# A transformer block on eight cores: scores and maxima from 32-bit operands to 16-bit operands in two parts

## The chip, the cores and the metric

The kernel runs on the 8 cores of one Trainium2 chip, one program per core, with no traffic between the cores. Each core computes 256 of the 2048 rows of the output, and gets the whole input with its own rows first. The metric is the device time of the slowest core in microseconds (us): 234.73 is the median of three runs (234.72 to 234.93).

A core has TensorE (matmuls; PE in the rows, and PEld for its weight loads), VectorE (DVE), ScalarE (ACT), GpSimd (POOL), and SyncE (SP), which here only issues DMAs. Each engine runs its own list of instructions in order; semaphores tie the lists together.

## The reference

All in float32, for x of 2048 x 128:

```python
x = x + 0.5 * ffn(layernorm(x))     # silu(x wg) * (x wu) wd, hidden 384
x = x + attention(layernorm(x))     # 16 heads of 64
x = x + 0.5 * ffn(layernorm(x))
# attention(z):
q = z @ wq @ fcq_w + fcq_b; k = z @ wk @ fck_w + fck_b; v = z @ wv @ fcv_w + fcv_b
out = softmax(q k^T / 8) v          # per head
return out @ fco_w + fco_b
```

The weights are drawn so large that scores are large too; the softmax needs the row's maximum taken off, and scores need more than one 16-bit part.

## The kernel before

**Folding.** Keys of all heads have the common factor z @ wk, 64 wide. The kernel keeps one K (64 x 2048) and folds each pair of heads' weights into a matrix MH, so that a step "qp" makes the queries of two heads (one block of 512 columns) from TQ = (z @ wq) and a row of ones. There are 8 blocks. The bias of the keys adds a constant per query, "c", which only the shift sees.

**Scores.** A score tile (128 keys x 512 queries) is two matmuls into one bank, lines 1233 and 1234: KK against QQ, and K1 against QL. KK holds the rounded keys in rows 0 to 63 and what the rounding left in rows 64 to 127; QQ holds the rounded queries twice; K1 holds the rounded keys and two rows of ones; QL what rounding left of the queries, and in rows 64 and 65 minus the shift in two parts. The format of all four is a 32-bit one (F32R).

**Maxima.** The shift of a query is near its largest score. "M" steps (line 1048) multiply 128 queries (every second column of QQ, as weights) with 512 keys, and VectorE reduces the bank to one column (line 833). In the attention loop some maxima come as pairs of half-height matmuls (line 1056: KK's upper rows and K_below's lower rows). 16 maxima make one block's shift; `shift_stage` on VectorE (lines 790 to 815) makes it in 6 small linked operations, and SP moves it into QL by four DMAs (line 464).

**The loop.** A step is two key tiles of a block, 64 steps in all. ScalarE takes the exponential of a step's scores twice: into Ph as 16-bit (line 702) and into Pf (the tile `work`) as 32-bit (line 712); GpSimd subtracts the two into Pl (line 540). TensorE multiplies Ph (line 1278) and Pl (line 1302) with the values, and both with ones for the row sums (line 1305). Steps alternate between two pairs of score banks, S. The list of TensorE is written out in double cycles of four steps (lines 1328 to 1350): scores t, scores t+1, two high products, scores t+2, product, scores t+3, product, then the low products and sums of four steps, with maxima of the next block in between (`units_behind`). Every second double cycle has an "out" job, which multiplies the sum of a finished block with the folded output weights (line 1262), and VectorE adds it to X (line 914) after the row sums came back by four DMAs (lines 474 and 939). A job's bank is free when VectorE has used it; there are two.

**The opening.** Lists written out by hand (`TENSOR_BEFORE`, `SCALAR_BEFORE`, `VECTOR_BEFORE`, lines 89 to 111) give each engine's order until the loop: layer norm, first feed-forward (T0, H0, D0), second norm (T1), folding (fqT, fkT, wvT, MH), keys and values (K, V), queries, first maxima. A step that needs a PSUM bank takes the next of four in turn (`bank_and_use`, line 128), and waits until the step four places earlier in that list has been emptied.

Of the kernel before, what the change touches and what calls it, by code (L numbers as in the profile page):

```python
# [29 lines left out]
T_RANGE = 32768.0  # L30

# [34 lines left out]
SHIFT_STAGES = 6  # L66
# [11 lines left out]
def maxima(block, first, last):  # L78
# [12 lines left out]
    "H0 4", "wvT 0", "T0 2", "H0 5", "D0 0", "H0 6", "H0 7", "T0 3", "H0 8", "fkT 0", "wvS 0", "D0 1", "H0 9",  # L91
    "H0 10", "MH 0", "H0 11", "T1 0", "D0 2", "TQ 0", "V 0", "K 0", "qp 0", "D0 3", "MH 1", "T1 1", *maxima(0, 0, 2),
# [14 lines left out]
    "biases 0", "H0 4", "wvT 0", "T0 2", "H0 5", "D0 0", "H0 6", "H0 7", "ln1 0", "T0 3", "H0 8", "D0 1", "H0 9",  # L107
    "ln1 1", "H0 10", "D0 2", "H0 11", "ln1 2", "qp 0", "V 0", "K 0", "D0 3", "ln1 3", *maxima(0, 0, 3), "K 1",
# [10 lines left out]
           "rewarm", "xb", "shift")  # L119
# [114 lines left out]
def build(nc, z, wq, wk, wv, fcq_w, fcq_b, fck_w, fck_b, fcv_w, fcv_b, fco_w, fco_b, w_gate, w_up, w_down,  # L234
          out):
    ctx = ExitStack()
    with ctx:
# [11 lines left out]
        K_below = sb("K_below", [P, SEQ], F32R)  # L249
# [52 lines left out]
        aback = sb("aback", [P, 1])  # L302
        GG = sb("GG", [P, HEADS * EMBED])
# [4 lines left out]
        KK = sb("KK", [P, SEQ], F32R)  # L308
        K1 = sb("K1", [P, SEQ], F32R)
# [7 lines left out]
        shift = sb("shift", [P, TPB, 2])  # L317
        shift_parts = sb("shift_parts", [P, 2, TPB])
# [25 lines left out]
        deq_ready = sem("deq_ready")  # L344
        stats_ready, factors_ready = sem("stats_ready"), sem("factors_ready")
# [18 lines left out]
        shift_chain = sem("shift_chain")  # L364
# [68 lines left out]
        def _(sp):  # L433
# [973 lines left out]
```

## Time and profile before

| | us |
|---|---|
| median of 3 runs | 234.73 |
| the profiled execution | 235.57 |
| its span on the slowest core (first to last instruction) | 233.4 |
| busy: TensorE, ScalarE, GpSimd, VectorE | 223.2, 175.3, 164.5, 155.5 |

The profile is of one execution on the slowest core. Line numbers (L1233) are those of the kernel. Matmuls are pipelined: a matmul's duration in the group rows contains its way through the array, and the distance from one to the next is read from the chain of waits. That chain goes back from the last instruction, at each step to what released it.

### The profile page before, as it was taken

What the parts mean: (1) busy time and instruction counts of PE and PEld (TensorE: products, weight loads), DVE (VectorE), ACT (ScalarE), POOL (GpSimd) and SP (SyncE); (2) the same over time, 40 slices, a digit from 0 to 9 for tenths busy, and PEclk for the clock granted to TensorE, in tenths of its full rate; (3) what the DMA queues carried; (4) which work ended last, traced back from release to release, by engine and by line L of the source; (5) the groups of instructions that cost most, each with busy time, mean ns of one, the idle gap of its engine ahead of it and who ended that gap; (6) DMA issues with size and microseconds to landing.
All of it is one profiled execution on the core that took longest, in us unless ns stands there. A gap on an engine that the chain in (4) does not pass through costs nothing.

```text
span 233.4 us, 4368 instructions; the slowest of 8 cores (231.4 to 233.4 us)
## 1 busy us (share of the span) xinstructions
PE 223.2 (96%) x1538; PEld 142.3 (61%) x1538; DVE 155.5 (67%) x373; ACT 175.3 (75%) x252; POOL 164.5 (70%) x128
## 2 busy tenths in 40 slices
PE   7899999999999999999999999999999999999972
PEld 7757678677664656557555665655656564545662
DVE  0699786998686577748747865875776575535442
ACT  2489999877895978688497857959777797997320
POOL 6346752817799789897968969888896986776010
PEclk9999999999999999999999999999999999999999
DMA  5870003253100000000000000000000000000000
GB/s 140 208 185 1 1 3 67 55 120 83 40 3 0 0 3 1 1 3 2 1 3 0 1 5 0 1 5 0 0 3 1 0 1 3 1 2 3 0 0 25
DMA packets 15240, 5.67 MB, mean 24 GB/s; under 512 B 9241, under 2 KB 14514, under 8 KB 15218
## 3 DMA queue, kind: packets, MB, share of 16 engines
q1 hardware_dynamic: 14274, 4.79, 10.5%
q10 hardware_dynamic: 944, 0.59, 1.0%
q8 instruction: 13, 0.21, 0.4%
q14 instruction: 9, 0.07, 0.1%
HBM read 3.09 MB, written 0.13 MB: 14 GB/s over the span
## 4 chain that ended last, share of the span: by engine, by line
PE 87%; DVE 4%; DMA 2%; ACT 2%; issue 2%; POOL 1%; POOLq 0%; ACTq 0%; DVEq 0%
PE banks L1233 14%; PE banks L1234 12%; PE banks L1302 12%; PE banks L1278 11%; PE banks L1048 9%; PE banks L1056 5%; PE banks L1041 5%; PE banks L1121 3%; PE banks L1262 3%; PE banks L1020 3%; DMA X<-in_z 2%; PE banks L1145 2%; PE banks L1157 2%; PE banks L1173 1%; PE banks L1200 1%
## 5 line engine op out<-in xcount | busy, mean ns | idle before, releaser
L540 POOL TENSOR_TENSOR Pl<-work,Ph 128x1024 f16<-128x1024 f32 (+1 forms) x63 | 126.3, 2029 | 23.1 <-ACT work L712 22.8
L833 DVE TENSOR_REDUCE pm<-banks 128x1 f32<-128x512 f32 x128 | 84.9, 687 | 38.1 <-PE banks L1056 23.4
L702 ACT ACTIVATE Ph<-banks 128x1024 f16<-128x1024 f32 x64 | 66.3, 1036 | 25.6 <-PE banks L1234 25.4
L712 ACT ACTIVATE work<-banks 128x1024 f32<-128x1024 f32 x63 | 65.6, 1041 | 0.6 <-POOL Pl L540 0.5
L1233 PE MATMUL banks<-QQ,KK 128*128 128x512 f32 x128 | 54.7, 428 | 1.1 <-DVE QL L898 0.5
L1234 PE MATMUL banks<-QL,K 66*128 66x512 f32 x128 | 50.8, 397 | 0.0
L1278 PE MATMUL banks<-Ph,TT 128*128 128x512 f16 x128 | 38.1, 384 | 0.0
L1048 PE MATMUL banks<-KK,QQ 128*128 128x512 f32 x80 | 36.7, 476 | 0.0
L1233 PEld LDWEIGHTS banks<-QQ,KK 128*128 128x128 f32 x128 | 24.2, 189 | 12.8 <-issue 5.4
L1302 PE MATMUL banks<-Pl,TT 128*32 128x512 f16 x256 | 31.0, 381 | 0.0
L1305 PE MATMUL banks<-Pl,ones 128*32 128x512 f16 x128 | 30.9, 381 | 0.0
L1305 PE MATMUL banks<-Ph,ones 128*32 128x512 f16 x128 | 30.9, 381 | 0.0
L1234 PEld LDWEIGHTS banks<-QL,K 66*128 66x128 f32 x128 | 24.3, 190 | 4.1
L1302 PEld LDWEIGHTS banks<-Pl,TT 128*32 128x32 f16 x256 | 11.2, 96 | 15.3 <-issue 5.0
L1048 PEld LDWEIGHTS banks<-KK,QQ 128*128 128x128 f32 x80 | 15.4, 196 | 7.8 <-issue 1.6
L1278 PEld LDWEIGHTS banks<-Ph,TT 128*128 128x128 f16 x128 | 7.8, 98 | 16.9 <-issue 13.9
L953 DVE TENSOR_TENSOR Pl<-work,Ph 128x512 f16<-128x512 f32 x11 | 9.8, 894 | 8.7 <-ACT work L712 7.5
L1312 PE MATMUL banks<-ident 128*128 128x128 f32 x90 | 13.7, 311 | 1.5 <-POOL ident L492 1.5
L1312 PEld LDWEIGHTS banks<-ident 128*128 128x128 f32 x90 | 12.7, 223 | 2.0 <-POOL ident L492 1.5
L1056 PE MATMUL banks<-K_below,QQ 64*128 64x512 f32 x24 | 12.1, 503 | 0.3 <-DVE pm L833 0.3
L1056 PE MATMUL banks<-KK,QQ 64*128 64x512 f32 x24 | 12.2, 508 | 0.0
L516 POOL TENSOR_SCALAR var_eps<-meanvar 128x4 f32<-128x4 f32 (+1 forms) x9 | 2.0, 227 | 14.3 <-DVE meanvar L759 13.9
(146 smaller groups left out, 309.0 us busy)
## 6 DMA issues: line engine op xcount, KB each, us to landing
X<-in_z SPq DMA_DIRECT2D x4, 256.0 KB, 7.2
QQ<-QQ SPq DMA_DIRECT2D x16, 64.0 KB, 2.0
fo_u<-in_fco_w SPq DMA_DIRECT2D x1, 512.0 KB
K<-KK SPq DMA_DIRECT2D x4, 128.0 KB, 2.3
K_below<-KK SPq DMA_DIRECT2D x4, 128.0 KB, 2.3
QL<-shift_parts SPq DMA_DIRECT2D x28, 1.0 KB, 2.0
moved_sums<-fo_u SPq DMA_DIRECT2D x28, 1.0 KB, 2.0
fq<-in_fcq_w SPq DMA_DIRECT2D x1, 256.0 KB, 4.1
```

The costliest lines, as they stand in the source:

```text
L540: nc.gpsimd.tensor_tensor(Pl[:, t % RING, part], Pf[:, t % 2, part], Ph[:, t % RING, part], ALU.subtract).then_inc(lo_ready, 1)
L702: nc.scalar.activation(Ph[:, t % RING, :].rearrange("p (k q) -> p k q", k=KPS), scores, ACT.Exp)
L712: nc.scalar.activation(Pf[:, t % 2, :].rearrange("p (k q) -> p k q", k=KPS), scores, ACT.Exp).then_inc(exp_done, 1)
L833: return nc.vector.reduce_max(pm[:, block_ % 2, tile, chunk:chunk + 1], full, AXX)
L1048: return nc.tensor.matmul(full, every(QQ, QB * block_ + first_of(tile)), KK[:, tokens(chunk)], start=True, stop=True)
L1056: return nc.tensor.matmul(full, every(QQ, QB * block_ + first_of(tile))[half(a), :], keys[half(a), tokens(chunk)], start=True, stop=True)
L1233: nc.tensor.matmul(S[t % 2][:, k, :], KK[:, keys], QQ[:, tokens(g)], start=True, stop=False)
L1234: last = nc.tensor.matmul(S[t % 2][:, k, :], K1[0:SCORE_ROWS, keys], QL[0:SCORE_ROWS, tokens(g)], start=False, stop=True)
L1278: nc.tensor.matmul(UB, TT[:, KPS * js + k, :, :].rearrange("p a d -> p (a d)"), Ph[:, s % RING, QB * k:QB * (k + 1)], start=js == 0 and k ...
L1302: nc.tensor.matmul(UB[rows, :], TT[:, KPS * js + k, 0, rows], lo, start=False, stop=final, skip_group_check=True)
L1305: last = nc.tensor.matmul(SUMB[32 * n:32 * (n + 1), :], ones16[:, :], part, start=first, stop=final)
L1312: nc.tensor.matmul(bank[:, 0:P], ident[:, :], ident[:, :], start=True, stop=True)
```

## The change

KK, QQ, K1, QL, K_below and the parts of the shift become 16-bit floats (F16). So that they fit the range of that format, keys are multiplied with one factor and queries with another; both come from a bound that the chip works out of the weights. ScalarE's exponentials undo the product of the two factors with a scale that is read from a tile.

Three steps are new. "tallest" (VectorE) takes the largest absolute values along the rows of wq, wk, fck_w and the transposed fcq_w with its bias. "ranges" turns these four columns into rows on TensorE, and VectorE reduces and combines them into two factors and the product of their inverses. "scales" spreads the three numbers over 128 partitions with a matmul; VectorE copies them, scales wk and fills the row of ones of TQ. The keys come from the scaled wk, and TQ and the key biases are scaled as ScalarE copies them. The shift has 5 stages in place of 6, and for block 0 a copy of it in 32-bit (first_shift) for the transposes of "nm".

The core of the diff, with the places where it repeats itself left out:

```diff
-SHIFT_STAGES = 6
+SHIFT_STAGES = 5
 TENSOR_BEFORE
-    "H0 4", "wvT 0", "T0 2", "H0 5", "D0 0", "H0 6", "H0 7", "T0 3", "H0 8", "fkT 0", "wvS 0", "D0 1", "H0 9",
-    "H0 10", "MH 0", "H0 11", "T1 0", "D0 2", "TQ 0", "V 0", "K 0", "qp 0", "D0 3", "MH 1", "T1 1", *maxima(0, 0, 2),
+    "H0 4", "wvT 0", "T0 2", "H0 5", "D0 0", "H0 6", "H0 7", "ranges 0", "T0 3", "H0 8", "fkT 0", "wvS 0", "D0 1", "H0 9",
+    "H0 10", "scales 0", "MH 0", "H0 11", "T1 0", "D0 2", "TQ 0", "V 0", "K 0", "qp 0", "D0 3", "MH 1", "T1 1", *maxima(0, 0, 2),
 VECTOR_BEFORE
-    "biases 0", "H0 4", "wvT 0", "T0 2", "H0 5", "D0 0", "H0 6", "H0 7", "ln1 0", "T0 3", "H0 8", "D0 1", "H0 9",
-    "ln1 1", "H0 10", "D0 2", "H0 11", "ln1 2", "qp 0", "V 0", "K 0", "D0 3", "ln1 3", *maxima(0, 0, 3), "K 1",
+    "biases 0", "H0 4", "wvT 0", "T0 2", "H0 5", "D0 0", "tallest 0", "H0 6", "H0 7", "ln1 0", "T0 3", "H0 8", "ranges 0", "D0 1", "H0 9",
+    "ln1 1", "H0 10", "scales 0", "D0 2", "H0 11", "ln1 2", "qp 0", "V 0", "K 0", "D0 3", "ln1 3", *maxima(0, 0, 3), "K 1",
...
-        K_below = sb("K_below", [P, SEQ], F32R)
+        K_below = sb("K_below", [P, SEQ], F16)
-        QQ = sb("QQ", [P, BLOCKS * QB], F32R)
-        QL = sb("QL", [P, BLOCKS * QB], F32R)
+        QQ = sb("QQ", [P, BLOCKS * QB], F16)
+        QL = sb("QL", [P, BLOCKS * QB], F16)
...
@@ ScalarE
                 elif what == "TQ":
+                    act.wait_ge(scales_ready, 1)
+                    nc.scalar.activation(TQ[0:DK, :]..., ACT.Copy,
+                                         scale=scales[0:DK, 1:2]).then_inc(free_of(what, i), 1)
...
                     nc.scalar.activation(MH[:, own, :], full[:, :, 0:P], ACT.Copy, scale=DK ** -0.5)
-                    nc.scalar.copy(key_bias[:, own, :], full[:, :, P:HEAD_COLUMNS]).then_inc(free_of(what, i), 1)
+                    act.wait_ge(scales_ready, 1)
+                    nc.scalar.activation(key_bias[:, own, :], full[:, :, P:HEAD_COLUMNS], ACT.Copy,
+                                         scale=scales[0:DK + 1, 0:1]).then_inc(free_of(what, i), 1)
...
-                nc.scalar.activation(Ph[:, t % RING, :].rearrange("p (k q) -> p k q", k=KPS), scores, ACT.Exp)
+                nc.scalar.activation(Ph[:, t % RING, :].rearrange("p (k q) -> p k q", k=KPS), scores, ACT.Exp, scale=scales[:, 2:3])
...
                 nc.scalar.activation(Pf[:, t % 2, :].rearrange("p (k q) -> p k q", k=KPS), scores,
-                                     ACT.Exp).then_inc(exp_done, 1)
+                                     ACT.Exp, scale=scales[:, 2:3]).then_inc(exp_done, 1)
@@ VectorE
+                elif what == "tallest":
+                    dve.wait_ge(fill_ready, 1)
+                    dve.wait_ge(watt_in, 16 * 4)
+                    nc.vector.tensor_reduce(tallest[:, 0:2], w_in[:, 0:2, :], AXX, ALU.max, apply_absolute_value=True)
+                    dve.wait_ge(fc_in["fkT"], 16)
+                    nc.vector.tensor_reduce(tallest[0:DK, 2:3], fk[:, :], AXX, ALU.max, apply_absolute_value=True)
+                    wait_emptied(dve, "fqT", 0)
+                    wait_emptied(dve, "biases", 0)
+                    nc.vector.tensor_reduce(tallest[:, 3:4], fqT[:, :, :].rearrange("p c d -> p (c d)"), AXX, ALU.max,
+                                            apply_absolute_value=True).then_inc(tallest_ready, 1)
+                elif what == "ranges":
+                    full = take(dve, what, i)[0:1, :].rearrange("o (n p) -> o n p", p=P)
+                    link(nc.vector.tensor_reduce(bounds[:, :], full, AXX, ALU.max))
...
+                    nc.vector.reciprocal(scale_row[:, 0:2], ranges[:, :]).then_inc(free_of(what, i), 1)
+                elif what == "scales":
+                    nc.vector.tensor_copy(scales[:, :], take(dve, what, i)[:, 0:3]).then_inc(free_of(what, i), 1)
+                    wait_emptied(dve, what, i)
+                    nc.vector.tensor_scalar(wk_scaled[:, :], w_in[:, 1, :], scales[:, 0:1], None, ALU.mult)
+                    nc.vector.tensor_copy(TQ[DK:DK + 1, :], scales[DK:DK + 1, 1:2].to_broadcast([1, OWN])
+                                          ).then_inc(scales_ready, 1)
@@ TensorE
+                elif what == "ranges":
+                    pe.wait_ge(tallest_ready, 1)
+                    for n in range(4):
+                        last = transpose(full[0:1, P * n:P * (n + 1)], tallest[:, n:n + 1])
+                elif what == "scales":
+                    wait_emptied(pe, "ranges", 0)
+                    pe.wait_ge(const_ready, 5)
+                    last = nc.tensor.matmul(full[:, 0:3], ones[0:1, :], scale_row[:, :], start=True, stop=True)
...
                 elif what == "K":
                     wait_emptied(pe, "T1", i)
-                    pe.wait_ge(watt_in, 16 * 4)
-                    last = nc.tensor.matmul(full[0:DK, :], w_in[:, 1, :], X1T[:, own], start=True,
+                    pe.wait_ge(scales_ready, 1)
+                    last = nc.tensor.matmul(full[0:DK, :], wk_scaled[:, :], X1T[:, own], start=True,
```

In "ranges", six small operations follow the reduction, each linked to the one before, with one more beside them. The score matmuls themselves, and the order of everything in the loop, are the same lines as before.

## Rows read from the trace of the kernel before

**Rows 1.** Part 4 of the page: the chain that ended last, by engine.
```profile
PE 87%; DVE 4%; DMA 2%; ACT 2%; issue 2%; POOL 1%; POOLq 0%; ACTq 0%; DVEq 0%
```
**Rows 2.** Busy time in stretches: stretch, length, PE, PEld, DVE, ACT, POOL (x), clock, DMA.
```profile
41.00:52.40 11.40, 11.40 (x57) 7.78 (x55) 11.19 (x23) 8.89 (x24) 6.01 (x8) 1.00 0.39 87
...
74.95:184.58 109.63, 109.63 (x749) 64.67 (x748) 74.62 (x156) 85.95 (x94) 93.66 (x46) 1.00 0.03 2
...
222.00:225.00 3.00, 1.70 (x16) 1.54 (x16) 1.60 (x8) 0.00 (x0) 0.94 (x2) 1.00 0.00 0
```
**Rows 3.** Groups by line and shape: busy us, mean ns of one | idle before, releaser.
```profile
L540 POOL TENSOR_TENSOR Pl<-work,Ph 128x1024 f16<-128x1024 f32 x52 | 109.8, 2139 | 17.6 <-ACT work L712 17.5
L833 DVE TENSOR_REDUCE pm<-banks 128x1 f32<-128x512 f32 x128 | 84.9, 687 | 38.1 <-PE banks L1056 23.4 <-PE banks L1048 14.0
...
L712 ACT ACTIVATE work<-banks 128x1024 f32<-128x1024 f32 x63 | 65.6, 1041 | 0.6 <-POOL Pl L540 0.5
...
L1233 PEld LDWEIGHTS banks<-QQ,KK 128*128 128x128 f32 x128 | 24.2, 189 | 12.8 <-issue 5.4 <-ACT work L712 3.4 <-DMA QL<-shift_parts 0.2
...
L1048 PEld LDWEIGHTS banks<-KK,QQ 128*128 128x128 f32 x80 | 15.4, 196 | 7.8 <-issue 1.6 <-DVE pm L833 1.0
...
L1278 PEld LDWEIGHTS banks<-Ph,TT 128*128 128x128 f16 x128 | 7.8, 98 | 16.9 <-issue 13.9 <-ACT work L712 1.9
...
L689 ACT ACTIVATE GG<-banks,aback 128x512 f32<-128x512 f32 x4 | 2.5, 684 | 0.5 <-PE banks L1200 0.5
...
L641 ACT COPY X1T<-banks 128x512 f32<-128x512 f32 x4 | 2.3, 587 | 0.8 <-PE banks L1020 0.8
...
L869 DVE TENSOR_REDUCE amax<-banks 128x1 f32<-128x128 f32 x1 | 0.3, 280 | 0.0
```
**Rows 4.** The chain through two double cycles, output one first: start us, us, what.
```profile
124.86 0.44 PE banks L1233
...
132.48 0.63 PE banks L1056 x2
...
135.38 0.43 PE banks L1233
...
136.04 0.23 PE banks L1233
...
142.49 0.33 PE banks L1302 x2
...
144.34 0.44 PE banks L1056 x2
144.78 0.43 PE banks L1233
```
**Rows 5.** Timeline of the same stretch, other engines: start us, us, instruction [idle before].
```profile
126.94 2.46 SPq L474 DMA_DIRECT2D moved_sums<-fo_u  x4
...
130.87 0.17 DVE L939 TENSOR_REDUCE qsum<-moved_sums 128x4 f32<-128x8 f32 x1 [0.18 <-DMA moved_sums<-fo_u]
...
131.29 1.25 DVE L914 SCALAR_TENSOR_TENSOR X<-banks,rsum,X 128x128 f32<-128x128 f32 x4
...
136.54 1.02 ACT L702 ACTIVATE Ph<-banks 128x1024 f16<-128x1024 f32 x1 [2.54 <-PE banks L1234]
...
139.27 1.05 ACT L712 ACTIVATE work<-banks 128x1024 f32<-128x1024 f32 x1
```
**Rows 6.** The chain in the opening: D0 1, then H0 9 and H0 10.
```profile
26.26 1.45 PE banks L1121 x24
27.71 1.73 PE banks L1041 x8
```
**Rows 7.** Timeline of VectorE in the opening: linked operations, D0 0, ln1 0's statistics.
```profile
20.39 0.16 DVE L871 RECIPROCAL arec<-asafe 128x1 f32<-128x1 f32 x1
20.59 0.15 DVE L872 TENSOR_SCALAR aback<-asafe 128x1 f32<-128x1 f32 x1
...
22.57 0.69 DVE L864 SCALAR_TENSOR_TENSOR X<-banks,X 128x512 f32<-128x512 f32 x1 [0.19 <-PE banks L1121]
...
25.30 0.86 DVE L756 BATCH_NORM_STATS2 stats<-X 128x6 f32<-128x128 f32 x4
```

More of the change, by code:

```diff
@@ L30 @@
 T_RANGE = 32768.0
+K_RANGE = 512.0
+Q_RANGE = 32768.0
+SHIFT_UNIT = 32768.0
+SMALLEST = 1e-9
 OWN = SEQ // CORES
@@ L118 @@
 NO_BANK = ("norm0", "norm1", "norm2", "ln0", "ln1", "ln2", "H0", "H2", "HP0", "bv_fo", "scores", "warm",
-           "rewarm", "xb", "shift")
+           "rewarm", "xb", "shift", "tallest")
 LAST_HIDDEN, FIRST_SCORES = TENSOR_BEFORE.index(("H0", NTB * HC - 1)), TENSOR_BEFORE.index(("scores", 0))
@@ L302, in build @@
         aback = sb("aback", [P, 1])
+        tallest = sb("tallest", [P, 4])
+        bounds = sb("bounds", [1, 4])
+        query_terms = sb("query_terms", [1, 2])
+        ranges, scale_row = sb("ranges", [1, 2]), sb("scale_row", [1, 3])
+        scales = sb("scales", [P, 3])
+        wk_scaled = sb("wk_scaled", [P, DK])
         GG = sb("GG", [P, HEADS * EMBED])
         bout = sb("bout", [P, EMBED])
-        KK = sb("KK", [P, SEQ], F32R)
-        K1 = sb("K1", [P, SEQ], F32R)
+        KK = sb("KK", [P, SEQ], F16)
+        K1 = sb("K1", [P, SEQ], F16)
         TT = sb("TT", [P, TILES, 2, DK], F16)
@@ L494, in _ @@
             fill(nc.gpsimd.memset(minus_half[:, :], -0.5), 3)
-            fill(nc.gpsimd.memset(K1[DK:SCORE_ROWS, :].bitcast(F32), 1.0), 4)
+            fill(nc.gpsimd.memset(K1[DK:SCORE_ROWS, :], SHIFT_UNIT), 4)
             fill(nc.gpsimd.memset(ones[:, :], 1.0), 5)
@@ L648, in around @@
                 elif what == "TQ":
-                    nc.scalar.copy(TQ[0:DK, :].rearrange("k (p u) -> k u p", u=OWN_TILES), take(
-                        act, what, i)[0:DK, 0:OWN].rearrange("k (u p) -> k u p", u=OWN_TILES)).then_inc(free_of(what, i), 1)
+                    act.wait_ge(scales_ready, 1)
+                    nc.scalar.activation(TQ[0:DK, :].rearrange("k (p u) -> k u p", u=OWN_TILES), take(
+                        act, what, i)[0:DK, 0:OWN].rearrange("k (u p) -> k u p", u=OWN_TILES), ACT.Copy,
+                                         scale=scales[0:DK, 1:2]).then_inc(free_of(what, i), 1)
                 elif what == "fkT":
@@ L709, in probabilities @@
                         nc.scalar.activation(Pf[:, t % 2, QB * k:QB * (k + 1)], scores[:, k, :],
[L710 removed]
+                                             ACT.Exp, scale=scales[:, 2:3]).then_inc(exp_done, 1)
                     return
                 nc.scalar.activation(Pf[:, t % 2, :].rearrange("p (k q) -> p k q", k=KPS), scores,
[L713 removed]
+                                     ACT.Exp, scale=scales[:, 2:3]).then_inc(exp_done, 1)
             def copy_products(g):
@@ L824, in left_by_rounding @@
                 elif what == "K":
-                    to, full, hi = KK[DK:P, own], full[0:DK, :], KK[0:DK, own].bitcast(F32)
+                    to, full, hi = KK[DK:P, own], full[0:DK, :], KK[0:DK, own]
                 else:
@@ L959, in copy_sums @@
                 nc.vector.tensor_copy(sums, SUMB[DK:P, :]).then_inc(sums_copied, 1)
-            nc.vector.memset(TQ[DK:DK + 1, :], 1.0).then_inc(fill_ready, 1)
+            nc.vector.memset(tallest[:, :], 0.0).then_inc(fill_ready, 1)
             for what, i in VECTOR_BEFORE:
```

55 lines of the change are left out of this document (32 added, 23 removed).

## The prediction

> **What bounds the kernel now.** I read the chain of waits first, then busy time by stretches, the groups by shape, the chain and the timeline of one block of the attention loop, and last the opening stretch. TensorE holds 87% of the chain [rows 1]. From 74.95 to 184.58 us, eleven double cycles of the attention loop (four steps each), it is busy without a gap, at a granted clock of 1.00, while ScalarE has 85.95 us of work and GpSimd 93.66 of 109.63 [rows 2]. So the format counts where TensorE pays for it. The group rows give the price of the format: a weight load of the 32-bit operands takes 189 ns, of a 16-bit one 98 [rows 3]. In the chain a 32-bit score matmul takes 0.23 us, and 0.43 where its load is exposed, behind the paired maxima; the 16-bit product behind such a pair takes 0.33 in all [rows 4], and eight 16-bit matmuls of the opening take 1.73 us, 0.216 each [rows 6]. After the change I take 0.216 for a score or maximum, 0.32 with an exposed load.
>
> **The loop, part by part.** I put time 0 where the pair of maxima ahead of a double cycle's first scores ends. Double cycles alternate: plain (no "out" job) and output (with it).
>
> *A plain one*, 135.38 to 144.78, lasts 9.40 us [rows 4]. TensorE's own sum falls: first scores 0.43 to 0.32; the other 15 scores and 4 single maxima 0.235 to 0.216 (-0.36); eight high products 0.225 to 0.216 (-0.07); two pairs 0.43 to 0.32 (-0.22); together -0.76, to 8.64.
>
> But the exponentials now read their scale from a [128,1] tile. A ScalarE copy of 128x512 out of PSUM takes 587 ns; the same size with a scale from a tile takes 684, 97 more [rows 3]. 127 exponentials of 1024 columns (1041 ns now [rows 3], one started each 0.91 us: three starts from 136.54 to 139.27 [rows 5]) become 1.13 us long at a period of 1.00. That the period grows with the duration is a choice; the other case is a rival.
>
> Where this bites: the fourth scores of a double cycle reuse the bank that the second step's second exponential empties. Now it begins at 139.27 and ends at 140.32, 4.94 after 0 [rows 5], and TensorE's chain passes that place without a wait. After the change the first four scores end at 0.32 + 3 x 0.216 = 0.97, ScalarE starts at 1.00, and the exponential ends at 1.00 + 3 x 1.00 + 1.13 = 5.13. TensorE would be there at 0.97 + 0.22 + 0.86 + 0.43 + 0.22 + 0.43 + 0.22 + 0.86 + 0.22 + 0.43 = 4.86. With 0.06 us for the semaphore and 0.10 for the load, the scores go at 5.29: a stall of 0.43. The rest (0.86 scores, 0.43 products, 0.32 pair, 1.86 low products, 0.32 pair) ends at 9.10: -0.30, not -0.76.
>
> *An output one*, 124.86 to 135.38, lasts 10.52 [rows 4]. The second half of its first pair waits until VectorE has added the out job. VectorE cannot begin that earlier: the row sums travel by four DMAs issued from 126.94 on, arrive for the reduction at 130.87, and the adds run 131.29 to 132.54 [rows 5], 7.68 after 0. None of this is touched. The half then goes at 7.68 + 0.06 + 0.10 + 0.22 = 8.06 where it now ends at 133.11 - 124.86 = 8.25 [rows 4]; 1.86 and 0.32 follow: 10.24, that is -0.28. The ScalarE stall is covered here by the out job's 0.93.
>
> Six plain and five output ones: 6 x 9.10 + 5 x 10.24 = 105.8 against 109.63 [rows 2]: **-3.8**. The first double cycle, bound by ScalarE at its start and by VectorE's shift chain at its end, gains by one shift stage less (0.20, the step from one linked small operation to the next [rows 7]), two loads and a few matmuls: **-0.6**. After 184.58 ScalarE binds with ten steps of longer exponentials, and TensorE's shorter scores between them just outweigh that: **-0.5** (estimate by the same prices). GpSimd's remainders stay 2.14 us each [rows 3], 8.5 per double cycle, under 9.10.
>
> **The opening.** Three steps are added to VectorE's list, and one of them is in TensorE's way. The banks of the set-up steps rotate by four: the fourth bank user after "ranges" is "D0 1", so that D0 1 may not start before VectorE has emptied ranges. On VectorE these now come in a row from D0 0's store (22.57 [rows 7], next start 23.18): tallest, H0 6, H0 7, ln1 0, T0 3, H0 8, ranges. A reduction of 128 columns takes 280 ns, of 512 columns 687 [rows 3]; so 1024 take 1.23 and 520 take 0.70. Tallest, four maxima in three instructions, is 0.28 + 1.23 + 0.70 less 0.09 of overlap each: 1.95. H0 6, H0 7, T0 3 and H0 8 are about 0.60 each, ln1 0 is 1.24 (0.86 of statistics [rows 7] and the aggregates). Ranges is one reduction of 512 (0.69) and a chain of six small operations at 0.20 with one more beside it: 1.85. The sum is 23.18 + 1.95 + 2.40 + 1.24 + 1.85 = 30.6. D0 1 now starts at 26.26 [rows 6]: 4.3 us later, with some 2.8 us of it idle on TensorE. "scales" then adds a matmul (0.2) and 0.65 us on VectorE, and ScalarE's MH 0 and TQ 0 wait for it; but T1 0, D0 2 and H0 11 are behind D0 1 anyway, and scales ends about when ScalarE comes to MH 0, near 36.7. Queued behind MH 0 are H0 11's gate and the table load, which I find no later than the rest. From 41.0 to 52.4 VectorE is busy 11.19 of 11.40 [rows 2], so the delay cannot be worked off there, nor do TensorE's shorter maxima help: **+4.3**. Bounds: +2 if VectorE's slack takes in half of it, +6 if scales comes late as well. The seven maxima after 52.4 and the first scores lose exposed loads: **-0.6**. Halved QQ and K moves, the 16-bit memset and the extra copy in "shift 0" (one stage less there) lie beside this work: nothing, at most 0.2 either way. The shift moves stay four issues behind VectorE, ahead of the sums on SP's queue: nothing.
>
> Sum: 4.3 - 0.6 - 0.6 - 3.8 - 0.5 = -1.2. The profiled execution, 235.57 us with 233.4 of span, becomes 234.4; the median shown, 0.84 lower, becomes **233.5**.
>
> The page "ScalarE: Activation LUTs", section "What ACT_TABLE_LOAD costs", of the Trainium skill has each [128,1] operand add about 93 ns and the overlap of neighbours stay; the trace's 97 agrees, on a copy, and by this rule the sum is the one above, while without it the first rival holds.
>
> **The rivals.**
> (1) The tile scale lengthens an exponential but not its period (hidden under the one before). The stall in plain cycles falls from 0.43 to 0.05, with what the first and last cycles wait for ScalarE: some 3.2 us less, 230.3. For it: exponentials start 0.91 apart though each takes 1.04, so start-up is partly hidden. Against: nothing shows that the hidden part grows. 12%.
> (2) On the other side: slower. Maxima take every second query as weights. In 32 bits this strided load takes 196 ns, as long as the plain one, and the only 16-bit loads of the trace are contiguous [rows 3]. If a strided 16-bit load still takes 0.19, the two pairs of each double cycle keep 0.10 each: +2.2 over eleven, with the first cycle and the late maxima of the opening +2.8 in all, 236.3. It decides the sign from 0.05 us more per load on. 12%. The Trainium skill's page "TensorE: Matmul & The Clock Gate", section "Weight-path perf modes — Fast Weight Load (FWL) and DoubleRow", gives every 128-column load that isn't fp32 the fast read, strided ones too; by that the sum stays and this rival is out, but no run shows it yet.
> (3) The opening costs more: scales late as well, or TensorE's clock falls to its lower level in its wait of 2.8 us. The trace never shows less than 1.00, not even where TensorE is busy 1.70 of 3.00 us [rows 2]. At half clock D0 1 and the two hidden steps behind it (1.45 + 1.73 [rows 6]) would double, +3.2: 236.7; with scales late, 235.2. 14%.
> (4) The opening costs 2 less, VectorE's gaps taking in part of the delay: 231.5. 12%.
> (5) The change doesn't do what it says: a 16-bit score streams no faster than a 32-bit one. Then each cycle keeps only the loads; in plain cycles ScalarE binds anyway, so under 1 us goes: 234.4. It is in the forecast's own range.
>
> **How the numbers follow.** The forecast has 50%, with an own range of 232.3 to 234.9. From (1) to (2) the range is 230.3 to 236.3; half of (3) and the far ends lie outside. About 0.2% (0.47 us) is what a measurement of this kernel can tell from no change. Faster: (1), (4) and some three quarters of the forecast, 60%. Same: the forecast's upper part and a little of (3), 16%. Slower: (2), most of (3), 24%.
>
> **What would show it.** Exponentials of 1.13 us starting 1.00 apart; weight loads of scores and maxima near 98 ns; a wait of TensorE on ScalarE ahead of the fourth scores of plain double cycles (9.1 long), and output ones near 10.2; D0 1 starting near 30.6 with TensorE idle before it, the first scores some 3.7 us later than 60.57. Strided loads near 190, an exponential period of 0.91, or a D0 1 near 28 would make the number wrong.

## The result, and the profile after

The changed kernel takes 247.50 us (median of 4 runs, 247.18 to 248.05) against 234.72 for the kernel before: a ratio of 1.0548 with a 95% interval of 1.0525 to 1.057. The forecast was 233.5 with a range of 230.3 to 236.3. The profiled execution has a span of 245.2 us where the kernel before had 233.4. One of the ten runs of ranges_late below, 260.61 us, fell into a slower state, with a lower granted clock on four cores: its ratio leaves that run out, and the median without it would be 233.56 instead of 233.66.

One number splits the loss in two: when ScalarE starts the first exponential (its first row in ScalarE's timeline), and how long the program runs from there.

| kernel | first exponential | from there to the end |
|---|---|---|
| before | 61.79 | 171.6 |
| changed | 70.69 | 174.5 |
| difference | +8.9 | +2.9 |
| forecast | +3.7 | -4.9 |

So both halves were misjudged, the opening by 5.2 us and the loop by 7.8. The page of the changed kernel (made from a core with a span of 245.1 us; its views below are of the slowest core) shows a first sign of it, in its row of TensorE's granted clock (40 slices of 6.1 us) and its chain of waits:

```profile
PEclk9999959999999959999999999999999999999999
...
PE 56%; DVE 17%; ACT 9%; issue 8%; DMA 4%; SPq 4%; POOLq 0%; POOL 0%; DVEq 0%; ACTq 0%
```

VectorE holds 17% of the chain where it held 4% [rows 1], and the clock row has two dips, in the sixth and the fifteenth slice. The kernel before has none.

The groups by line and shape (busy us, mean ns of one | idle before) show what the format did, and four rows that answer to nothing in the kernel before:

```profile
L718 ACT ACTIVATE Ph<-banks,scales 128x1024 f16<-128x1024 f32 x64 | 72.2, 1128 | 23.7 <-PE banks L1290 23.6
L1289 PEld LDWEIGHTS banks<-QQ,KK 128*128 128x128 f16 x128 | 12.7, 99 | 26.7 <-ACT work L728 9.1 <-issue 5.3 <-DMA QL<-shift_parts 3.7
L1095 PEld LDWEIGHTS banks<-KK,QQ 128*128 128x128 f16 x80 | 8.1, 103 | 14.4 <-DVE pm L847 6.2 <-issue 2.8
L827 DVE SCALAR_TENSOR_TENSOR shift_parts<-shift,shift_parts 128x4 f16<-128x4 f32 x8 | 11.6, 1446 | 0.1
L825 DVE TENSOR_SCALAR shift_parts<-shift 128x4 f16<-128x4 f32 x8 | 3.8, 480 | 0.3
L911 DVE TENSOR_TENSOR ranges<-query_terms 1x1 f32<-1x1 f32 x1 | 1.1, 1076 | 0.0
L909 DVE SCALAR_TENSOR_TENSOR query_terms<-bounds 1x1 f32<-1x1 f32 x1 | 1.1, 1056 | 0.0
```

The weight loads fell from 189 and 196 ns [rows 3] to 99, and 103 for the strided ones; the exponentials rose from 1.04 to 1.13 us. That is as forecast. But L827, an operation on 128x4 numbers, takes 1.45 us on average, and L909 and L911, on a single number each, take over 1 us. The forecast had operations of this size at 0.20.

**The opening.** The chain of waits from the step ranges to D0 1 and H0 9, H0 10 (start us, us, what):

```profile
29.78 0.99 DVE query_terms L909
...
30.80 1.09 DVE ranges L911
...
31.91 0.15 DVE scale_row L912
...
32.19 2.74 PE banks L1168 x24
34.93 3.30 PE banks L1088 x8
```

GpSimd's timeline in the same stretch (two operations, merged):

```profile
29.61 2.26 POOL L543 TENSOR_TENSOR work<-Ph,work 128x512 f16<-128x512 f32 x2
```

By their own rows L909 and L911 take 1.06 and 1.08 us, and they end 0.01 us after the first and the second of GpSimd's two L543 operations. L912, of the same kind as L911 but after GpSimd has finished, takes 0.15. TensorE stands still from 27.91 to 32.19, and what follows takes twice its time: D0 1 2.74 us instead of 1.45, H0 9 and H0 10 3.30 instead of 1.73 [rows 6].

**The first double cycle.** From the timeline (start us, us, instruction, idle before it):

```profile
79.21 6.29 POOL L552 TENSOR_TENSOR Pl<-work,Ph 128x1024 f16<-128x1024 f32 x3
...
82.05 1.41 DVE L825 TENSOR_SCALAR shift_parts<-shift 128x4 f16<-128x4 f32 x1
83.49 2.04 DVE L827 SCALAR_TENSOR_TENSOR shift_parts<-shift,shift_parts 128x4 f16<-128x4 f32 x1
...
86.18 0.60 PE L1103 MATMUL banks<-K_below,QQ 64*128 64x512 f16 x1 [3.33 <-DVE pm L847]
```

Two small operations sit out two of GpSimd's remainders, 3.4 us; the maxima queue behind them on VectorE, and TensorE waits 3.33 us for a bank. Busy time by stretches for both places (stretch, length, PE, PEld, DVE, ACT, POOL, granted clock, DMA):

```profile
31.00:32.00 1.00, 0.00 (x0) 0.00 (x0) 0.97 (x3) 0.00 (x0) 0.87 (x1) 0.58 0.00 0
32.00:38.00 6.00, 5.81 (x32) 3.57 (x32) 2.15 (x8) 2.18 (x7) 0.00 (x0) 0.50 0.00 0
...
84.00:86.00 2.00, 0.00 (x0) 0.00 (x0) 2.00 (x2) 0.00 (x0) 1.51 (x1) 0.94 0.00 0
86.00:92.00 6.00, 5.82 (x14) 2.06 (x15) 2.80 (x5) 3.34 (x4) 1.16 (x1) 0.50 0.05 0
```

In both places the granted clock goes to 0.50, its lower level of 1.2 GHz, before the idle time has ended, and stays there for the next 6 us of work. So there are three suspects: small operations of VectorE that wait for GpSimd (theory A), the bank of D0 1 (theory B), the longer exponentials (theory C); and the clock on top of the waits.

### The profile page after: what moved, and what is told of

It reads as the page before. It is cut to its first block, busy times and chain, and to the rows that moved or that the text cites. A ratio compares the mean times of both kernels' runs of the same rounds, so it can differ in the third digit from the quotient of the medians.

```text
span 245.1 us, 4392 instructions; the slowest of 8 cores (243.0 to 245.2 us)
## 1 busy us (share of the span) xinstructions
PE 222.9 (91%) x1544; PEld 115.5 (47%) x1544; DVE 171.1 (70%) x380; ACT 185.8 (76%) x252; POOL 163.2 (67%) x128
## 4 chain that ended last, share of the span: by engine, by line
PE 56%; DVE 17%; ACT 9%; issue 8%; DMA 4%; SPq 4%; POOLq 0%; POOL 0%; DVEq 0%; ACTq 0%
PE banks L1358 9%; PE banks L1289 6%; DVE pm L847 6%; PE banks L1290 5%; PE banks L1334 5%; PE banks L1088 4%; ACT Ph L718 4%; PE banks L1103 4%; PE banks L1168 4%; PE banks L1368 4%; PE banks L1095 4%; DMA moved_sums<-fo_u 3%; ACT work L728 3%; SPq L486 3%; PE banks L1067 3%
## 5 line engine op out<-in xcount | busy, mean ns | idle before, releaser
L718 ACT ACTIVATE Ph<-banks,scales 128x1024 f16<-128x1024 f32 x64 | 72.2, 1128 | 23.7 <-PE banks L1290 23.6
L728 ACT ACTIVATE work<-banks,scales 128x1024 f32<-128x1024 f32 x63 | 71.3, 1131 | 0.6 <-POOL Pl L552 0.6
L1289 PE MATMUL banks<-QQ,KK 128*128 128x512 f16 x128 | 49.7, 389 | 4.2 <-ACT work L728 2.5
L1290 PE MATMUL banks<-QL,K 66*128 66x512 f16 x128 | 49.6, 388 | 0.0
L1095 PE MATMUL banks<-KK,QQ 128*128 128x512 f16 x80 | 29.9, 390 | 1.2 <-DVE pm L847 0.9
L1289 PEld LDWEIGHTS banks<-QQ,KK 128*128 128x128 f16 x128 | 12.7, 99 | 26.6 <-ACT work L728 9.3
L1290 PEld LDWEIGHTS banks<-QL,K 66*128 66x128 f16 x128 | 12.7, 99 | 10.7 <-issue 0.8
L1095 PEld LDWEIGHTS banks<-KK,QQ 128*128 128x128 f16 x80 | 8.1, 103 | 14.4 <-DVE pm L847 6.5
L620 ACT ACTIVATE sg<-banks 128x512 f32<-128x512 f32 (+1 forms) x15 | 8.3, 554 | 7.7 <-PE banks L1088 6.7
L1103 PE MATMUL banks<-K_below,QQ 64*128 64x512 f16 x24 | 9.5, 396 | 4.5 <-DVE pm L847 3.3
```

The costliest lines, as they stand in the source:

```text
L718: nc.scalar.activation(Ph[:, t % RING, :].rearrange("p (k q) -> p k q", k=KPS), scores, ACT.Exp, scale=scales[:, 2:3])
L728: nc.scalar.activation(Pf[:, t % 2, :].rearrange("p (k q) -> p k q", k=KPS), scores, ACT.Exp, scale=scales[:, 2:3]).then_inc(exp_done, 1)
L1095: return nc.tensor.matmul(full, every(QQ, QB * block_ + first_of(tile)), KK[:, tokens(chunk)], start=True, stop=True)
L1103: return nc.tensor.matmul(full, every(QQ, QB * block_ + first_of(tile))[half(a), :], keys[half(a), tokens(chunk)], start=True, stop=True)
L1289: nc.tensor.matmul(S[t % 2][:, k, :], KK[:, keys], QQ[:, tokens(g)], start=True, stop=False)
L1290: last = nc.tensor.matmul(S[t % 2][:, k, :], K1[0:SCORE_ROWS, keys], QL[0:SCORE_ROWS, tokens(g)], start=False, stop=True)
```

## The experiments

All times are medians of 4 to 10 runs, each compared with the kernel before on the same chip in the same session (medians 234.6 to 235.4). The last two columns come from the profiled execution, as in the table above. columns, opening and opening_warm change the changed kernel; both is the first two together; ranges_late builds on both; const_scale, nm_early and probe build on ranges_late, tallest_late on nm_early; old_two_inputs changes the kernel before. In the code shown the prefixes (`nc.vector.`, `ALU.`) and `link(...)` are left out, and `...` stands for lines left out.

| kernel | us | ratio to before, 95% interval | first exponential | from there to the end |
|---|---|---|---|---|
| columns | 240.01 | 1.0216 (1.0183 to 1.0248) | 70.85 | 167.3 |
| opening | 244.37 | 1.0397 (1.0362 to 1.0433) | 67.72 | 174.2 |
| both | 237.22 | 1.0091 (1.0056 to 1.0126) | 67.91 | 166.9 |
| ranges_late | 233.66 | 0.9933 (0.9912 to 0.9954) | 64.09 | 167.4 |
| opening_warm | 245.10 | 1.0456 (1.0392 to 1.0521) | 68.08 | 174.3 |
| const_scale | 230.78 | 0.9834 (0.9813 to 0.9855) | 63.15 | 165.8 |
| old_two_inputs | 241.28 | 1.0277 (1.0252 to 1.0301) | 61.59 | 177.1 |
| nm_early | 236.68 | 1.0077 (1.0050 to 1.0103) | 65.59 | 168.5 |
| tallest_late | 237.71 | 1.0123 (1.0095 to 1.0151) | 68.56 | 167.7 |

**columns**

```diff
-  done = tensor_scalar(shift_parts[:, 0, :], shift[:, :], 1.0 / SHIFT_UNIT, None, mult)
+  for q in range(TPB):
+      done = tensor_scalar(shift_parts[:, 0, q:q+1], shift[:, q:q+1], 1.0 / SHIFT_UNIT, None, mult)
...
-  done = scalar_tensor_tensor(shift_parts[:, 1, :], shift[:, :], 1.0 / SHIFT_UNIT, shift_parts[:, 0, :], mult, subtract)
+  for q in range(TPB):
+      done = tensor_scalar(shift_parts[:, 1, q:q+1], shift[:, q:q+1], 1.0 / SHIFT_UNIT,
+                           shift_parts[:, 0, q:q+1], mult, subtract)
```

> The last two shift stages are done column by column with one tensor operand each (8 operations of 128x1 in place of two of 128x4); result and all else as in the changed kernel. Theory A (VectorE's small operations with two SBUF tensors, or with a 16-bit result, wait until the running GpSimd operation ends, and the wait lets TensorE's granted clock fall): the stages stay under 0.2 us per operation, the 3.4 us in which TensorE stands still at 82.8 of the changed kernel shrink to under 1, the granted clock stays above 0.9 there, and the time falls from 247.5 by about 5 us, to 242.5 (241 to 244). Theory B (only the opening costs: D0 1 waits for a bank): within 0.7 us of 247.5. Theory C (the longer exponentials cost): within 0.7 us of 247.5.

Its timeline of VectorE in the first double cycle, with GpSimd busy from 73.12 to 85.68 without a gap, and its busy time in the stretch behind it:

```profile
82.22 0.34 DVE L826 TENSOR_SCALAR shift_parts<-shift 128x1 f16<-128x1 f32 x4
82.59 0.58 DVE L830 TENSOR_SCALAR shift_parts<-shift,shift_parts 128x1 f16<-128x1 f32 x4
```

```profile
86.00:92.00 6.00, 5.90 (x40) 2.31 (x41) 3.57 (x7) 6.00 (x7) 4.58 (x3) 1.00 0.01 0
```

Four times as many operations (eight for two) now take 0.92 us instead of 3.45, the wait of TensorE shrinks from 3.33 to 0.80, and the clock stays at 1.00. The time falls by 7.5 us, more than the 5 expected, and 240.01 lies outside the 241 to 244. By the starts of the exponentials that open each block of 8 steps, the first block goes from 23.46 to 18.38 us (-5.1), and all that follows loses another 2.2: in the changed kernel L827 takes 1.43 to 2.05 us in each of the later blocks too, which the expectation had left out. How much of the 5.1 is the wait and how much the lower clock behind it, no run tells apart. Theories B and C alone are out.

**opening**

```diff
-  scalar_tensor_tensor(query_terms[:, 1:2], bounds[:, 2:3], DK ** 0.5 / Q_RANGE, bounds[:, 3:4], mult, mult)
-  tensor_tensor(ranges[:, 1:2], query_terms[:, 0:1], query_terms[:, 1:2], mult)
-  tensor_tensor(scale_row[:, 2:3], ranges[:, 0:1], ranges[:, 1:2], mult)
+  tensor_scalar(query_terms[:, 1:2], bounds[:, 2:3], DK ** 0.5 / Q_RANGE, bounds[:, 3:4], mult, mult)
+  tensor_scalar(ranges[:, 1:2], query_terms[:, 0:1], query_terms[:, 1:2], None, mult)
+  tensor_scalar(scale_row[:, 2:3], ranges[:, 0:1], ranges[:, 1:2], None, mult)
```

> Of the changed kernel only the three 1x1 operations in the step ranges that take two SBUF tensors are turned into operations with one tensor and a scalar read from a 1x1 tile. Theory A: the two at 1.06 and 1.08 us take 0.15 each, the second matmuls of D0 1 start near 30.4 instead of 32.19; if the granted clock still falls to 0.50 in the shorter wait, the time falls by 1.6 to 2, to 245.7; if it doesn't fall, by about 5, to 242.5. Theory B (the bank alone): the same place of D0 1, as the bank stays taken until the chain ends, so 245.7 as well; it is told from A by the durations of the two operations. Theory C: no change, 247.5.

The same part of its chain, and the clock behind it:

```profile
29.65 0.13 DVE query_terms L909
...
29.80 0.21 DVE ranges L911
...
30.37 2.29 PE banks L1169 x24
```

```profile
31.00:32.00 1.00, 1.00 (x12) 1.00 (x10) 0.00 (x0) 0.00 (x0) 0.74 (x1) 0.50 0.00 0
```

The two operations take 0.13 and 0.21 us of the chain (0.19 and 0.20 by their own rows), though both start while a GpSimd operation runs. D0 1 starts at 30.37. The forecast had 30.6 for it: with the waits on GpSimd gone, its working of the bank holds to 0.2 us. TensorE still stands still for 2.59 us and the clock still falls. It comes back sooner, at 0.92 on average from 34 to 36, so the gain (3.0 us up to the first exponential, 3.1 in the medians) lies above the 1.8 of the wait itself, and the time 1.3 below the 245.7 expected for a clock that falls.

**both** is the two edits together.

> Both edits together: shift stages by columns, and one-tensor operations in the step ranges. Theory A: the two gains add up, 240.7 (237.5 if the granted clock doesn't fall in the opening), and what is left over the kernel before is the wait of D0 1 for its bank with the clock's fall behind it. Theory C: over 245.

The gains add up: 7.5 + 3.1 = 10.6 against the 10.3 measured. The 237.22 lies next to the 237.5 that was expected for a clock that stays up, but by luck: the clock does fall in the opening (0.7 in the sixth slice of its row), and the case that came true had 240.7. What made up for it is that both single gains were larger than expected. From the first exponential on it runs 166.9 us, 4.7 less than the kernel before. What is left of the loss lies ahead of it.

**ranges_late** is both, and in addition another place for ranges, scales and MH 0.

```diff
 TENSOR_BEFORE
-  "H0 7", "ranges 0", "T0 3", "H0 8", "fkT 0", "wvS 0", "D0 1", "H0 9", "H0 10", "scales 0", "MH 0", "H0 11", "T1 0", "D0 2",
+  "H0 7", "T0 3", "H0 8", "fkT 0", "wvS 0", "D0 1", "ranges 0", "H0 9", "H0 10", "H0 11", "T1 0", "scales 0", "MH 0", "D0 2",
 SCALAR_BEFORE
-  "H0 10", "T1 0", "MH 0", "H0 11", "TQ 0",
+  "H0 10", "T1 0", "H0 11", "MH 0", "TQ 0",
 VECTOR_BEFORE
-  "H0 8", "ranges 0", "D0 1", "H0 9",
+  "H0 8", "D0 1", "H0 9", "ranges 0",
```

> Both edits, and in addition the step ranges is put behind D0 1 on TensorE and behind H0 9 on VectorE, scales behind T1 0, MH 0 behind scales, so that the bank of D0 1 is again the one that D0 0 leaves free. Theory A with the bank: D0 1 starts near 26.5 as before, the granted clock stays at 1.00 up to the first scores, D0 3 comes at 37 (36 before, 45.2 after), the first scores at 62; with 11 double cycles 0.1 to 0.3 shorter each than before the time is 232 to 235. If the clock falls all the same, 238 to 240. Theory C (exponentials): the loop from the first scores on is longer than before, the time above 238 though the opening is mended.

The bank of D0 1 is free again when it is wanted, the longest idle time of TensorE in the opening is 0.70 us, but for 1.01 right ahead of the first scores, and the clock row has no dip:

```profile
PEclk9999999999999999999999999999999999999999
```

The first exponential comes 3.8 us earlier than in "both". This version beats both kernels: 0.9933 of the kernel before, with the whole interval below 1, and 13.8 us less than the changed one. The time is within the 232 to 235 expected; the opening is later than expected, with D0 1 at 27.27 (26.5), D0 3 at 38.69 (37) and the first scores at 63.02 (62). Its chain shows the loop as the forecast had described it, an output double cycle ending at 135.83 and a plain one behind it:

```profile
125.30 0.37 PE banks L1107 x2
...
135.51 0.32 PE banks L1107 x2
135.83 0.32 PE banks L1293
...
139.97 1.01 ACT work L728
...
141.03 0.39 PE banks L1293
...
144.67 0.37 PE banks L1107 x2
```

The output cycle lasts 10.16 us (125.67 to 135.83; forecast 10.24), the plain one 9.21 (135.83 to 145.04; forecast 9.10). In the plain one TensorE waits for ScalarE ahead of the fourth scores, which go 5.20 after the start (forecast 5.29).

**opening_warm**

```diff
+ if (what, i) == ("D0", 1):
+     keep_warm(give("scales", 0), 14)      # 14 matmuls of 128x128 into the bank that scales fills later
  full = give(what, i)
```

> The changed kernel with one addition: while TensorE waits for the bank of D0 1 it runs 14 matmuls of 128x128 on the identity into the bank that the step scales fills later; no wait is taken away and the two slow 1x1 operations stay. It sets the price of the clock's fall apart from the price of the wait. If the lower granted clock is what lengthens the work behind the wait: D0 1 starts at 32.2 as in the changed kernel, the granted clock stays at 1.00 from 31 to 38, D0 1 takes 1.45 us instead of 2.74, the first scores come near 66.4 instead of 69.6, and the time is 244.3 (243.5 to 245). If what is behind the wait is late for another reason (VectorE's and ScalarE's chains), the first scores stay within 0.7 us of 69.6 and the time at 247.5.

Its chain from the end of ranges on:

```profile
32.38 1.51 PE banks L1171 x24
33.89 1.73 PE banks L1089 x8
```

D0 1 waits as long as in the changed kernel, but with TensorE kept at work the clock stays at 1.00 and D0 1, H0 9 and H0 10 take their old times. The first exponential comes 2.6 us earlier, the time falls by 2.4 (2.2 by the ratios). That is the price of the clock in the opening, apart from the wait's; 3.2 had been expected, and 245.10 lies just outside the 243.5 to 245. That there is a gain is clear of noise (the intervals of the two ratios, 1.0392 to 1.0521 and 1.0525 to 1.057, do not meet), but its size in the medians is loose: the four runs go from 243.66 to 246.61.

**probe**

```diff
+ def probe(n):          # behind each maximum of the loop, eight kinds in turn; excerpt
+     if k == 0:   tensor_tensor(probe_32[:, to], probe_in[:, 0, :], probe_in[:, 1, :], add)
+     elif k == 1: tensor_scalar(probe_32[:, to], probe_in[:, 0, :], 0.5, None, mult)
...
+     elif k == 6: tensor_reduce(probe_32[:, to], probe_in[...] as "p q a", AXX, add)
+     else:        tensor_scalar(probe_16[:, 4*n:4*n+1], probe_in[:, 0, 0:1], 0.5, None, mult)
```

> The mended kernel (ranges_late) with one extra small VectorE operation behind each of the maxima of the loop, of eight kinds in turn, on tiles of their own that nobody reads: a sum of two 128x4 tensors, a product with a constant (32-bit and 16-bit result), a copy (32-bit, 16-bit), a product with a scalar from a tile, a reduction over pairs, and a product of one column with a 16-bit result. Only the durations are looked at. Theory A: the sum of two tensors has a median over 0.5 and a longest of about 2.1 us, ending with a GpSimd operation; the reduction, the single column and the product with a scalar from a tile stay under 0.25 in every instance; the 128x4 product with a constant and the copies are the open ones: in the changed kernel one in eight took 1.4. If the wait came from the 16-bit result, the 16-bit product, copy and single column wait and the sum of two tensors doesn't.

It ran once, in 270.11 us; only the durations and the clock of this run are used. The eight lines one by one (shortest/median/longest ns, first and last start, form):

```profile
L1023 DVE TENSOR_TENSOR probe<-probe_in x13: 151/1072/1642, 69.7 to 215.0; 128x4 f32<-128x4 f32 x13
L1025 DVE TENSOR_SCALAR probe<-probe_in x13: 153/1565/1834, 71.7 to 217.2; 128x4 f32<-128x4 f32 x13
L1027 DVE TENSOR_SCALAR probe<-probe_in x13: 152/153/1609, 73.8 to 219.3; 128x4 f16<-128x4 f32 x13
L1029 DVE COPY probe<-probe_in x13: 153/155/1618, 75.8 to 219.9; 128x4 f32<-128x4 f32 x13
L1031 DVE COPY probe<-probe_in x13: 152/1628/2018, 78.0 to 221.4; 128x4 f16<-128x4 f16 x13
L1033 DVE TENSOR_SCALAR probe<-probe_in x13: 215/1260/2003, 80.5 to 223.6; 128x4 f32<-128x4 f32 x13
L1035 DVE TENSOR_REDUCE probe<-probe_in x12: 145/147/152, 82.7 to 213.0; 128x4 f32<-128x8 f32 x12
L1037 DVE TENSOR_SCALAR probe<-probe_in x12: 140/145/147, 83.3 to 213.7; 128x1 f16<-128x1 f32 x12
```

Set against GpSimd's instructions: of the first six kinds, 42 of 78 start while a GpSimd operation runs. Of these, 41 end 0.02 to 0.03 us after that operation; one, which started 0.08 us before its end, took its usual 0.15. Every one that starts in a gap takes 0.15 to 0.22. The different medians of L1025 and L1027 only say how often each met a running operation. The reduction and the single column started beside a running one 8 and 10 times and never waited. So theory A was too narrow, and one of its expectations missed (the product with a scalar from a tile was to stay under 0.25, and took up to 2.00): it is not only two tensors. Sums, products and copies of four columns all wait, with a 32-bit result as with a 16-bit one; reductions don't, and neither do single columns with one tensor operand. With two tensor operands even one number waited (L909 and L911 of the changed kernel).

The Trainium skill states the mechanism, on the page "SBUF — State Buffer", section "Who interferes with whom": a VectorE instruction that reads two tensors from SBUF (against a GpSimd one that reads SBUF), or a copy, cast or tensor_scalar in a mode that uses two ports, needs the port pair that GpSimd works through, whoever comes first has it for its whole instruction, and a reduction never contends. The trace agrees: small operations that come second end 0.01 to 0.03 us after GpSimd's, and no reduction of the probe waited. That the lock holds both ways is seen in the kernel before, where VectorE and GpSimd share a remainder near the end: VectorE's part, L953 (128x512, two tensors), takes 0.69 us, but 1.53 and 1.66 where GpSimd was first, and GpSimd's part takes 1.67 instead of 1.16 to 1.18 where L953 started 0.04 us before it. The forecast had not weighed this lock.

**old_two_inputs**

```diff
-  done = total(tops[:, g, :, 2], tops[:, g, :, 0:2], negate=True)
+  done = scalar_tensor_tensor(tops[:, g, :, 2], tops[:, g, :, 0], -1.0, tops[:, g, :, 1], mult, subtract)
...
-  done = total(shift_parts[:, 1, :], shift[:, :, :])
+  done = tensor_tensor(shift_parts[:, 1, :], shift[:, :, 0], shift[:, :, 1], add)
```

> The kernel before, with two of its six shift stages turned from a reduction over pairs into an operation with two tensor operands (the negated sum and the last sum), numerically the same; nothing else. Theory A: these two take up to 2 us wherever GpSimd is running (median over 1, against 0.19 as reductions), the last block's stages and the first double cycle's suffer most, and the time goes from 235 to 238 to 242. Rival (it is the 16-bit result that waits, not the two tensors): both stay under 0.3, the time within 0.5 of the kernel before.

The groups by line:

```profile
L815 DVE TENSOR_TENSOR shift_parts<-shift 128x4 f32<-128x4 f32 x8 | 6.9, 857 | 0.3
L802 DVE SCALAR_TENSOR_TENSOR tops<-tops 128x4 f32<-128x4 f32 x8 | 6.8, 845 | 0.3
L798 DVE TENSOR_REDUCE tops<-pm 128x4 f32<-128x16 f32 x8 | 1.3, 165 | 0.1
```

Two operations per block in another form cost the old kernel 6.5 us, with 32-bit numbers throughout and nothing of the change in it. So it is not the 16-bit result that waits. The time is within the 238 to 242 expected, though the medians, 0.68 and 0.86 us, lie under the 1 us expected. Its first block goes from 18.01 to 23.45 us; in the changed kernel it was 23.46. Here too TensorE stands still in it, for 3.01 us up to 76.97, and the clock is at 0.50 from 77 to 83.

**const_scale**

```diff
- ACT.Exp, scale=scales[:, 2:3]      # in all three places; the undoing of the two factors is left out
+ ACT.Exp, scale=2.0 ** -24
```

> The mended kernel (ranges_late) with the factor of the exponentials a constant instead of a tile read per partition; this leaves the undoing of the scales out, so the probabilities are others. It prices the tile alone. If the 0.1 us by which each of the 127 exponentials is longer sets the period, as the prediction's row on the period had it: 233.7 goes to 230.4 (229.5 to 231.3), with the exponentials back at 1.04 and a double cycle 0.3 shorter. If TensorE or VectorE's maxima set the period all the same: within 0.7 of 233.7. If every exponential were on the path (16 in a block at 0.1): 222 to 225.

The group row of its first exponentials (64 of them) gives 1039 ns again. The time falls by 2.9 us by the medians and by 2.3 by the ratios; the forecast and its rival (1) lay 3.2 apart. In the profiled executions 1.6 us lie behind the first exponential and 0.9 ahead of it, where the edit changes nothing. So the tile's price is settled no closer than 1.6 to 2.9 us.

**nm_early** puts, on top of ranges_late, the copy "nm 0" ahead of two maxima on VectorE:

```diff
-  "shift 0", *maxima(1, 2, 3), *maxima(1, 1, 2), "nm 0",
+  "shift 0", "nm 0", *maxima(1, 2, 3), *maxima(1, 1, 2),
```

> The mended kernel (ranges_late) with nm 0 (the copy of the first block's shifts out of TensorE's bank) put directly behind the shift stages on VectorE, ahead of two maxima instead of behind them. In ranges_late these two maxima (1.2 us) stand on the chain of waits right ahead of the first scores at 63.0. If that chain is what sets the first scores: they come at 61.9 to 62.3 and the time is 232.8 (0.8 to 1.1 less than 233.7). If the maxima set the period from there on anyway, the gain is given back within the first blocks: 233.4 to 233.9.

A miss: 3.0 us slower than ranges_late (1.4% by the ratios), not 1 faster. From its timeline of TensorE, and its busy time behind it:

```profile
63.69 0.59 PE L1293 MATMUL banks<-QQ,KK 128*128 128x512 f16 x1 [2.15 <-DVE pm L850]
```

```profile
64.00:68.00 4.00, 4.00 (x11) 1.42 (x10) 1.89 (x3) 2.12 (x2) 0.51 (x2) 0.50 0.05 12
```

The first scores also wait for the last of the early maxima, so the copy only changed places with what they wait for. TensorE's idle time ahead of them is 2.15 us instead of 1.01, and this time the clock falls.

**tallest_late** moves, on top of nm_early, the four reductions of tallest behind H0 9, ranges behind H0 10 and scales behind V 0.

> As nm_early, and in addition VectorE's step tallest (four reductions, 2 us) is moved from behind D0 0 to behind H0 9, ranges behind H0 10, scales behind V 0, so that they don't stand ahead of the evictions that TensorE waits for. In ranges_late TensorE stood still for 0.6 us between 30 and 34 and D0 3 came 2.9 us later than in the kernel before. If VectorE's 2 us at 23 to 25 are the cause: D0 3 comes at 36.5 to 37.5 instead of 38.9, and the time is 231 to 232.3. If the step only moves the wait (scales are then late for TQ and K 0): 233 to 235.

A second miss, 4.1 us slower than ranges_late (1.9% by the ratios). TensorE's own step ranges, now behind H0 10, needs tallest, and VectorE comes to it only at 29.93: the chain runs through tallest up to 31.93, and TensorE is idle from 29.64 to 32.07. The clock falls behind that, and once more (with nm_early's order) behind 64.74 to 66.85. D0 3 starts at 41.46; 36.5 to 37.5 had been expected.

## Why the prediction was wrong

**The step that failed in the loop** is the term "one shift stage less (0.20, ...)". It prices every shift stage, the two new ones too, as one linked small operation, and has no term for a wait on GpSimd. The price came from linked VectorE operations in the opening [rows 7]. Those are single columns with one tensor operand, which the probe shows never to wait; the new stages are four columns wide, and GpSimd runs over them in the loop. With that term taken out (both), the stretch from the first exponential on is 4.7 us shorter than before, where the forecast had 4.9; with it, 2.9 longer. So what the term left out is 7.6 us, the waits and the lower clock behind the first of them together, and nearly the whole error of the loop. The extra copy in "shift 0", put at "nothing", met GpSimd as well: it took 0.53 us (0.17 in ranges_late). The trace of before could have warned. All six of its shift stages are reductions, GpSimd is busy for 93.66 of 109.63 us [rows 2], and an operation that reads two tensors beside GpSimd shows the wait in its longest case:

```profile
L953 DVE TENSOR_TENSOR Pl<-work,Ph x11: 681/693/1655, 192.1 to 214.7; 128x512 f16<-128x512 f32 x11
```

**In the opening** the mechanism was named, the bank that holds D0 1 until VectorE has emptied ranges, and its working was good: 30.6 forecast, 30.37 once the GpSimd waits are gone. Three terms were wrong. The small operations of ranges were priced at 0.20 from the same rows; two of them took 1.06 and 1.08 (1.8 us of start). And the granted clock had been left to rival (3), on the argument that the trace had never shown less than 1.00 [rows 2]; but that trace has no stretch in which TensorE stands still for as long. In the changed kernel the clock fell. Kept up by filler matmuls it gives 2.6 us back. The third is the -0.6 for exposed loads at the end of the opening, which did not come: from the end of H0 10 to the first scores it is 31.4 us (38.23 to 69.62), 31.1 in the kernel before (29.44 to 60.57), and at its end TensorE waits for VectorE's copy nm, 1.02 us (0.54 before). What holds VectorE up there was not tested. Rival (3) named the place and put 3.2 on it; it failed as a total because it stood beside the bank alone.

**What held.** The 16-bit loads at 99 and, strided, 103 ns, which ruled out rival 2. Scores and maxima spaced 0.22, which ruled out rival 5. The exponentials at 1.13 us, started 1.00 apart (70.69, 71.70, 72.70, 73.70 on ScalarE's timeline), which ruled out rival 1 and its 230.3. The stall ahead of the fourth scores, in ranges_late. Both double cycles there, to some 0.1 us. The mended kernel's 233.66 lies next to the 233.5, partly by chance: it regains 1.4 us of the +3.7 in the opening that the forecast had counted as lost, and 0.7 of the -4.9 is missing in the loop.

**The account of the changed kernel**, from the kernel before, in the medians of the runs: +12.8 us. The column edit takes 7.5 of it back (waits and clock), the one-input edit in ranges 3.1, the later place of ranges 3.6 (237.22 to 233.66), together 13.8 with the 0.3 by which the first two overlap. That leaves the gain of 0.7%, and the tile scale still holds back 1.6 to 2.9 us more.

## What to carry to other kernels

Price a small operation by a row of its own form (width, number of tensors that it reads, where they lie) and by what the neighbouring engine does at that moment, not by its size: beside a busy GpSimd, a VectorE operation of four numbers per partition cost up to 2 us, and the same arithmetic as a reduction or by single columns 0.15 to 0.21 each. Then ask of every wait that is lengthened whether TensorE stands still in it: here such a wait was paid twice, once as idle time and once more in the granted clock behind it. Where a ring of banks orders the set-up, a new step takes a place in the ring as well as time: look up who comes round to its bank next.

## What the runs showed of the hardware

VectorE's lock-out goes by whole instructions of GpSimd. Small operations, from 1x1 to 128x8, end 0.01 to 0.03 us after the GpSimd operation, and 128x4 ones took up to 2.05 us that way; the 128x512 subtraction (0.69 us alone) ended 0.55 us after it, so that most of its own work still came behind the wait. A scalar read from a tile doesn't count as a second tensor when the operation is one column wide: L830 of columns, with one operand from a tile read as a scalar, took 0.205 to 0.218 in 32 of 32 cases.

The granted clock fell to 0.50 in or right behind TensorE's long idle times: those that end at 32.19 (4.28 us) and 86.18 (3.33) in the changed kernel, at 30.37 (2.59) in opening, at 32.07 (2.43) in tallest_late and at 63.69 (2.15) in nm_early; the work behind them took twice its time. Behind the 1.01 us up to the first scores of ranges_late it stayed at 1.00. But the length of one idle time doesn't decide it. In probe the clock fell behind two short ones, of 0.78 and 0.71 us, and stayed up in another stretch where TensorE was busy for a smaller share:

```profile
143.50:147.50 4.00, 2.51 (x13) 0.81 (x10) 4.00 (x7) 2.13 (x4) 2.71 (x2) 1.00 0.00 0
147.50:151.00 3.50, 3.50 (x10) 1.22 (x9) 3.46 (x5) 2.95 (x3) 2.26 (x2) 0.51 0.05 1
...
99.00:102.50 3.50, 1.70 (x7) 0.62 (x8) 3.50 (x7) 1.75 (x2) 3.34 (x4) 1.00 0.07 1
102.50:106.00 3.50, 3.50 (x20) 1.99 (x18) 3.40 (x9) 2.75 (x3) 2.89 (x2) 1.00 0.00 0
```

So these runs do not tell beforehand which idle time costs the clock. What they do show is a remedy: 14 matmuls that nobody reads, with the wait itself unchanged, kept it at 1.00 and brought the first exponential 2.6 us forward.
